# Key scaling on GpSimd, values three tiles behind the keys, and an earlier second weight split, in a fused encoder and attention kernel

### What is the reference?

```python
k = jnp.einsum('bsd,ed->bse', x, Wk).reshape(bsz, seqlen, HK, D)
v = jnp.einsum('bsd,ed->bse', x, Wv).reshape(bsz, seqlen, HK, D)
k = _rmsnorm(k, k_norm_w)      # per head: t * rsqrt(mean(t*t) + 1e-6) * w
k = _rope(k, pos)              # [t1*cos - t2*sin, t2*cos + t1*sin]
...
k_all = jnp.concatenate([kc, k], axis=1)
v_all = jnp.concatenate([vc, v], axis=1)
```

### What was edited?

The four per-head scalings of a key tile move from VectorE to GpSimd; VectorE keeps the inverse. GpSimd scales tile n-1 right after the sum of tile n. Values stand three tiles behind the keys in each half. The split of the second weight slot moves on ScalarE ahead of the conversion of the activations, and on VectorE to just before the first key tile; the splits of the next two slots follow values 5 and 7 instead of 6 and 7.

```diff
-KV_ORDER = [("k", 0), ("k", 1)] + [t for n in range(6) for t in (("v", n), ("k", n + 2))] + \
-    [("v", 6), ("v", 7), ("k", 8), ("k", 9)] + [t for n in range(8, 14) for t in (("v", n), ("k", n + 2))] + [("v", 14), ("v", 15)]
+KV_ORDER = [("k", 0), ("k", 1), ("k", 2)] + [t for n in range(5) for t in (("v", n), ("k", n + 3))] + \
+    [("v", 5), ("v", 6), ("v", 7), ("k", 8), ("k", 9), ("k", 10)] + [t for n in range(8, 13) for t in (("v", n), ("k", n + 3))] + \
+    [("v", 13), ("v", 14), ("v", 15)]
@@ GpSimd
+            def scale_key(n):
+                pool.wait_ge(s_kr2, n + 1)
+                pool.wait_ge(s_add, n + 1)
+                for r in range(REP):
+                    x = ab[:, n % 4, 0, D * r:D * r + D]
+                    pool.tensor_scalar(x, x, kms[:, n, r:r + 1], None, ALU.mult).then_inc(s_kn, 1)
+
             for kind, n in KV_ORDER:
                 if kind == "k":
                     pool.wait_ge(s_ab, n + 1)
                     pool.tensor_tensor(ab[:, n % 4, 0, :], ab[:, n % 4, 0, :], ab[:, n % 4, 1, :], ALU.add).then_inc(s_add, 1)
+                    if n >= 1:
+                        scale_key(n - 1)
+                elif n == 13:
+                    scale_key(KTILES - 1)
@@ ScalarE
             split_weights(0, 0)
+            split_weights(1, 1)
...
-                    if n == 0:
-                        split_weights(1, 1)
-                    elif n == 15:
+                    if n == 15:
                         split_weights(4, 0)
                 else:
                     value_high(n)
-                    if n == 14:
+                    if n == 13:
                         key_rms(KTILES - 1)
-                    elif n == 6:
+                    elif n == 5:
                         split_weights(2, 0)
@@ VectorE
+            split_weights(1, 1)
...
-            def normalise_key(n):
+            def inverse_rms(n):
                 dve.wait_ge(s_kr1, n + 1)
                 dve.reciprocal(kms[:, n, :], kms[:, n, :]).then_inc(s_kr2, 1)
-                dve.wait_ge(s_kr2, n + 1)
-                dve.wait_ge(s_add, n + 1)
-                for r in range(REP):
-                    x = ab[:, n % 4, 0, D * r:D * r + D]
-                    dve.tensor_scalar(x, x, kms[:, n, r:r + 1], None, ALU.mult).then_inc(s_kn, 1)
...
-                    if n == 0:
-                        split_weights(1, 1)
                     if n >= 1:
-                        normalise_key(n - 1)
+                        inverse_rms(n - 1)
...
-                    if n == 14:
-                        normalise_key(KTILES - 1)
-                    elif n == 6:
+                    if n == 13:
+                        inverse_rms(KTILES - 1)
+                    elif n == 5:
                         split_weights(2, 0)
```

### What does the profiler show before the change?

One profiled execution on the slowest core, in us unless ns is written; L12 is line 12 of the kernel. 1 busy time (PEld: TensorE's weight loads), 2 busy tenths in 40 slices (PEclk: granted clock), 3 DMA queues, 4 the chain that ended last, 5 costly groups with the idle time before them and its releaser, 6 DMA issues.

```text
span 1291.2 us, 32917 instructions
## 1 busy us (share of the span) xinstructions
PE 1182.8 (92%) x9497; PEld 773.4 (60%) x9497; DVE 918.1 (71%) x1980; ACT 740.8 (57%) x1693; POOL 653.8 (51%) x1104
## 2 busy tenths in 40 slices
PE   0778898979899999799999999999999999999995
PEld 0444655434455555388888888888888884444442
DVE  4846585889878888788888888888888875242345
ACT  1225555445557765477777777777777774131223
POOL 3612003534458884677777777777777740000020
PEclk9968999989999999799999999999999999999997
DMA  6300001547867764677877777777777779744001
GB/s 139 124 1 1 1 0 65 180 132 237 285 204 216 223 188 115 157 193 200 226 205 212 208 210 209 210 211 211 211 211 209 210 219 284 207 119 133 1 1 66
DMA packets 152926, 207.55 MB, mean 161 GB/s; under 512 B 16545, under 2 KB 106913, under 8 KB 152610
## 3 DMA queue, kind: packets, MB, share of 16 engines
q1 hardware_dynamic: 133746, 180.86, 50.0%
q10 hardware_dynamic: 19120, 25.96, 6.5%
HBM read 154.33 MB, written 52.43 MB: 160 GB/s over the span
## 4 chain that ended last, share of the span: by engine, by line
PE 84%; DVE 6%; issue 3%; ACT 3%; ACTq 1%; POOL 1%; DMA 1%; POOLq 0%; DVEq 0%
PE psum L1729 15%; PE psum L1806 13%; PE psum L1835 13%; PE psum L1886 13%; PE psum L1820 9%; PE psum L1743 2%; PE psum L1838 2%; PE psum L1587 2%; PE psum L1632 2%; PE psum L1818 2%; DVE ab L1345 1%; PE psum L1626 1%; PE psum L1808 1%; PE psum L1606 1%; DVE condT L1185 1%
## 5 line engine op out<-in xcount | busy, mean ns | idle before, releaser
L1729 PE MATMUL psum<-w,x 128*128 128x512 f16 x1152 | 265.9, 383 | 7.6 <-issue 4.1
L1440 DVE CUSTOM_DVE_ANT_0 prob<-psum,mask,nrow 128x544 f32<-128x544 f32 x256 | 199.4, 779 | 89.4 <-PE psum L1808 86.6
L666 POOL TENSOR_SCALAR prob<-prob,ri 128x544 f32<-128x544 f32 x256 | 184.3, 720 | 108.2 <-DVE ri L1447 99.4
L1806 PE MATMUL psum<-kring,q 128*128 128x512 f16 x768 | 224.6, 383 | 5.1 <-DMA q<-q_s 2.9
L992 ACT ACTIVATE phi<-psum 128x512 f16<-128x512 f32 (+1 forms) x256 | 166.0, 649 | 105.5 <-PE psum L1820 105.4
L1835 PE MATMUL psum<-phi,vring 128*128 128x128 f16 x2048 | 206.7, 219 | 1.7 <-DVE plo L1453 1.7
L1453 DVE TENSOR_TENSOR plo<-psum,phi 128x512 f16<-128x512 f32 (+1 forms) x256 | 193.6, 757 | 13.0 <-ACT phi L992 5.0
L984 ACT ACTIVATE prob<-prob,mx 128x544 f32<-128x544 f32 x256 | 191.7, 749 | 13.2 <-DVE mx L1440 6.6
L631 POOL COPY kring<-KT 128x256 f32 x512 | 188.2, 399 | 14.3 <-issue 6.8
L1729 PEld LDWEIGHTS psum<-w,x 128*128 128x128 f16 x1152 | 113.4, 99 | 130.3 <-issue 14.2
L1835 PE MATMUL psum<-plo,vring 128*128 128x128 f16 x1024 | 184.7, 219 | 0.0
(11 more groups left out here) (280 smaller groups left out, 1965.2 us busy)
## 6 DMA issues: line engine op xcount, KB each, us to landing
vring<-vc_s SPq DMA_DIRECT2D x512, 128.0 KB, 3.1
q_s<-stage SPq DMA_DIRECT2D x16, 1024.0 KB, 5.6
o_s<-oring SPq DMA_DIRECT2D x32, 512.0 KB, 2.6
q<-q_s SPq DMA_DIRECT2D x31, 512.0 KB, 3.3
oland<-o_s SPq DMA_DIRECT2D x8, 1792.0 KB, 11.7
KT<-in_vc ACTq DMA_DIRECT2D x32, 256.0 KB, 3.1
vc_s<-KT ACTq DMA_DIRECT2D x32, 256.0 KB, 4.1
wland<-in_wqT SPq DMA_DIRECT2D x8, 1024.0 KB, 8.4
```

Source lines behind the costliest of these rows:

```text
L666: pool.tensor_scalar(prob[:, slot, :], prob[:, slot, :], ri[:, slot:slot + 1], PSCALE, ALU.mult, ALU.mult).then_inc(s_pn, 1)
L1440: dve.tensor_tensor_reduce(out=prob[:, slot, :], in0=score(k), in1=mask[:, k // 8 % 2, :], scale=nrow[:, k // 8 % 2, group(k):group(k) + 1 ...
L1729: mm = pe.matmul(out, lhsT=lhsT, rhs=rhs, start=(k == 0 and a + b == 0), stop=(k == KC - 1 and a == 1))
L1806: pe.matmul(s[:, 0:LC].rearrange("p (a c) -> p a c", c=S), lhsT=q, rhs=kring16[:, par, 0:NPP, l, S * g:S * g + S], start=m == 0, stop=m == 2)
```

### How fast was the old version?

| what | before |
|---|---|
| median of three runs | 1293.53 us (1293.5 to 1294.74) |
| profiled execution | 1292.95 us, span 1291.2 us |
| TensorE matmul busy | 1182.8 us (92%) |
| VectorE busy | 918.1 us (71%) |
| ScalarE busy | 740.8 us (57%) |
| GpSimd busy | 653.8 us (51%) |
| mean granted TensorE clock | 0.963 |

### Faster or slower?

Slower: a run takes 0.66% more time than it did.

| | before | after |
|---|---|---|
| median | 1293.53 us (7 runs) | 1302.73 us (7 runs, 1299.56 to 1305.56) |
| ratio, 95% interval | 1 | 1.0066 (1.0052 to 1.0080) |
| profiled execution | 1292.95 us, span 1291.2 us | 1304.29 us, span 1302.2 us |
| key and value stage | 120.07 us | 126.78 us |

The kernel became slower by 9.2 us. From there to the end the two traces differ by 0.8 us (951.7 and 952.5 us). The stage began 3.5 us later in the trace of after; all that lies in the encoder, ahead of every instruction that the change touches, where the granted clock differs between the two (0.66 before and 0.83 after from 160 to 170 us, 1.00 and 0.83 from 190 to 200 us).

What follows compares the result with a forecast made beforehand. It took TensorE's 5.63 us a pair as the bound once VectorE lost the scalings. Steady pairs 5 us, start 1 to 2, middle 6 to 7 and end 1 to 2 sum to 13 to 16 us: 1280 us, range 1273 to 1290.

Steps and rivals of the forecast that it cites:

- the price on GpSimd: Key scalings moved to GpSimd: a 128-wide one near 0.26 us, four near 1.1 us, from 720 ns (128x544) and 399 ns (256-wide copy).
- that GpSimd had slack: Key and value stage: GpSimd's work in a pair grows from about 3 to about 4.1 us, below TensorE's 5.63.
- a tile's scalings end before its transposes are due: Key tiles: scaling should end about 5 us after the next key's projection, before the tile's transposes are due.
- The stated way to be slower: GpSimd's small scalings cost 0.82 us each, transposes wait some 1 us a pair more; about 1300 us, chance of slower 0.07.
- The steady pairs: Pairs of one key and one value tile: 0.4 us gained each, about 12 times, 5 us.
- The splits and the order: Key and value stage: earlier weight splits and later values cut TensorE's standing at its beginning, between its halves and at its close.
- the start: Beginning of the stage: the 3.4 us stand for VectorE's split goes, first transposes wait for GpSimd; 1 to 2 us gained.
- the middle: 265.31 to 291.34 us, between the halves: 11 us of standing, 6 to 7 us back by two value tiles and lighter VectorE.
- the end: Close of the stage: three value tiles cover the last scalings and the query split; 1 to 2 us gained.
- The step from stage to end: After the key and value stage: the query stage, paced by TensorE, should pass on the 13 to 16 us gained.

### Why was the prediction wrong?

**The cause.** The move of the key scalings to GpSimd made the kernel slower. Moved alone, into the kernel before, it gave 1301.88 us against 1294.00 us; the rest of the change without it gave 1290.58 us. The whole change gave 1302.73 us against 1293.53 us, so the gain of that rest was lost: with GpSimd setting the pace, the stage took 126.99 us without the new order and splits and 126.78 us with them. With the scalings left on GpSimd but done in 1.00 us a tile in place of 2.32 us, the changed kernel took 1282.80 us. That is the same engine, the same order and the same splits, and it gains 11.2 us where 13.5 us had been forecast: the time hangs on what the four instructions cost there.

**The step that failed first: the price on GpSimd.** The prediction took a 128-wide scaling as 0.26 us, on a line through a 544-wide scaling of 720 ns and a 256-wide copy of 399 ns. These are two different operations, and the line led outside both sizes. The row of the kernel after has four scalings in 2.32 us, 0.58 us each. From 544 columns (0.72 us, with a constant as a second factor) to 128 columns (0.58 us) the price hardly falls. A line through these two rows puts some 0.5 us on every instruction, whatever its width; that is an estimate, as the two forms are not quite the same. Written as a multiplication of two tensors with a broadcast operand, four cost 1.43 us, and one over all 512 columns 1.00 us, both shown by runs (1291.73 and 1282.80 us). The Trainium skill, in "GPSIMD Engine Reference" under "3.1 Elementwise — side-by-side cycle accounting", puts a two-input operation there at about 2.6 cycles an element, plus a dispatch of each instruction through two software hops; at its 1.2 GHz that is an estimate of 1.1 us for 512 elements ahead of the dispatch. The traces' 1.26 us for the sum agrees; their 1.00 us for the broadcast multiplication lies below it, and there the measurement decides.

**The step that failed with it: that GpSimd had slack.** The prediction added up GpSimd's work in a pair (one key and one value tile), about 4.1 us, found it below TensorE's 5.63 us, and took the engine as off the path. With the real price it is about 5.3 us in the mean (sum 1.27, scalings 2.32, one and a half subtractions of 1.12), which would still fit. What it missed is the coupling: ScalarE, whose queue runs in order, waits for GpSimd's subtraction of a value-cache chunk before it loads and stores chunks, and only then squares the next key. The scalings were put ahead of the subtraction, so they delay ScalarE, hence VectorE's rotation, hence GpSimd's next sum. ScalarE stood up to 4.0 us there, and a pair with two subtractions took 8.14 us. With these waits moved one chunk later and the four dear scalings kept, the kernel took 1290.80 us against 1294.00 us, 12 us less than the changed kernel; two pairs went from 12.81 to 11.88 us. So the loss needs both, the price and the loop, and lifting either turns it into a gain. The forecast that a tile's scalings end before its transposes are due failed with this: in the steady pairs of the changed kernel TensorE stood 0.4 to 2.3 us for them.

**The stated way to be slower named the right term, and not the loop.** It asked for scalings of 0.82 us each and gave 1300 us, with a chance of 0.07. They cost 0.58 us, with which GpSimd's 5.3 us a pair stay below TensorE's 5.63 us: by that reckoning there is no loss, and it was the loop that made one. That its 1300 us lie close to the 1302.73 us is luck. The chance was set too low for a sum that hung on a price taken from other shapes.

**The steady pairs.** Forecast was a gain of 0.4 us each, from 6.03 us to TensorE's 5.63 us. They took 6.4 us in the second half and 6.8 us in the first. With the one multiplication they took 5.78 us in the second half. VectorE's scalings are off the path there, as forecast, and the transposes hardly wait; but the chain that ended last runs through GpSimd even then, and not through TensorE alone, so that TensorE's 5.63 us was approached and not reached.

**The splits and the order.** That this part gains was right, but its size was not: the forecast had 8 to 11 us for the start, middle and end together, and with the scalings on VectorE it gave 3.4 us in the medians, 5.9 us of the stage in the trace (120.07 to 114.22 us). Most of what is missing is the middle. From the first key matmul to the transposes of the sixth key tile that trace took 41.1 us where before took 45.3 us, with one value tile less in it (2.6 us of matmuls); from there to the tenth key tile 28.0 us in place of 31.7 us, with the same tiles; from there to the first query tile 45.1 us in place of 43.1 us, with that value tile more. So the start gained an estimated 1.6 us, the middle 3.7 us and the end 0.6 us, where 1.4 to 2.4, 6 to 7 and 1 to 2 us were forecast.

The forecast took the 26.03 us in the middle of the stage as 60 matmuls, four groups of transposes and 11 us of standing. The timeline of before has 72 matmuls and three groups there:

```profile
265.15 5.34 PE L1729 MATMUL psum<-w,x 128*128 128x512 f16 x24
274.34 5.28 PE L1729 MATMUL psum<-w,x 128*128 128x512 f16 x12 [3.84 <-issue]
279.98 2.75 PE L1729 MATMUL psum<-w,x 128*128 128x512 f16 x12
284.92 0.66 PE L1743 MATMUL psum<-pkb,ab 128*128 128x128 f32 x4 [2.18 <-DVE ab L1345]
285.41 5.34 PE L1729 MATMUL psum<-w,x 128*128 128x512 f16 x24
```

The chain of waits lists 48 of these 72, as it holds only the pieces that lie on it. TensorE stood 6.0 us in the two waits, and 12 matmuls took 5.28 us in place of 2.75 us, at a granted clock of 0.50, the 1.2 GHz level. At the start the wait of 3.4 us for the weight split did go, but in the changed kernel TensorE stood 4.5 us for GpSimd's first scaled tile, where 1 to 2 us were forecast (3.0 us with the one multiplication, 3.4 us with the scalings on VectorE). The 24 matmuls after the 4.5 us took 7.03 us, as those after the 3.4 us of before had.

**What passes on.** The step from stage to end held within the noise: from the first transposed query tile to the end the traces of before and after differ by 0.8 us, and those of all seven kernels lie between 949.1 and 952.5 us, in no order of their stages.

**What stays open.** The stage explains 6.7 us of the 9.2 us. The trace of after began the stage 3.5 us later, through the encoder, which the change does not touch; so did those of two of the other kernels, and three did within 2 us of before. Whether that belongs to the execution or partly to the kernel, these traces can't tell, as runs of one kernel spread over 6 to 10 us. For the same reason only 8.6 of the 11.2 us that the one multiplication gained are seen in the stage of its trace.

### What carries over to other kernels?

Before work is moved to an engine with idle time, look for engines that wait for it in order: here ScalarE waited for GpSimd's least urgent work, and the urgent work put ahead of it came back to the keys by a loop. Take the price on the new engine from the same operation and size, or bound it from above by a wider instruction of the same operation (here 0.72 us at 544 columns, for a 0.58 us that had been put at 0.26 us); small instructions with a per-partition scalar are dear on GpSimd, and a broadcast multiplication over the whole tile does the same in less than half the time. A count of instructions is read from the timeline, not from the chain.

### What did the runs show of the hardware that was not expected?

On GpSimd, 128x128 scalings by a per-partition scalar followed each other every 0.58 us, 128x128 broadcast multiplications every 0.36 us, and a 128x512 broadcast multiplication took 1.00 us, less than the 1.26 us of a 128x512 sum of two full tensors.

VectorE's four scalings cost 0.88 us when GpSimd was idle and up to 3.46 us beside it. The timeline of before, first beside GpSimd's sum and two subtractions, then near the end of the stage, where GpSimd has nothing to do:

```profile
286.80 1.26 POOL L619 TENSOR_TENSOR ab<-ab 128x512 f32<-128x512 f32 x1 [2.41 <-DVE ab L1332]
287.17 3.46 DVE L1345 TENSOR_SCALAR ab<-ab,kms 128x128 f32<-128x128 f32 x4
288.02 1.16 POOL L612 TENSOR_TENSOR KT<-KT 128x512 f16<-128x512 f32 x1
289.39 1.16 POOL L612 TENSOR_TENSOR KT<-KT 128x512 f16<-128x512 f32 x1 [0.21 <-ACT KT L866]
...
329.87 0.88 DVE L1345 TENSOR_SCALAR ab<-ab,kms 128x128 f32<-128x128 f32 x4
```

It works the other way too. With the one multiplication on GpSimd, VectorE's weight split and that multiplication met:

```profile
314.30 2.39 DVE L1202 SCALAR_TENSOR_TENSOR w<-wland,w 128x2048 f16<-128x2048 f32 x1
314.50 3.09 POOL L620 TENSOR_TENSOR ab<-ab,kms 128x512 f32<-128x512 f32 x1
```

The multiplication, 1.00 us elsewhere, ran until 0.9 us after the split had ended. The Trainium skill, in "SBUF — State Buffer" under "Who interferes with whom", names an exclusive lock on a port pair that the two engines share, which a VectorE instruction with two inputs in SBUF contends for with a GpSimd instruction that reads SBUF. The two rows agree with it: the split has two such inputs, and the multiplication ended about its own length after the split.
